# Products of the input matrix as three fp32r passes behind the adjacency square

### What does this kernel compute?

```python
def _L0_gnn_ref(x, adj_mx, alpha_train, w, d, fc_in_w, fc_in_b, vt):
    N_STEPS = 8
    SPATIAL_SCALE = 1.0
    x0 = jax.lax.stop_gradient(x)
    h = jnp.einsum('bnd,ed->bne', x, fc_in_w) + fc_in_b
    alph = jax.nn.sigmoid(alpha_train)[:, None]
    d_clamped = jnp.clip(d, 0.0, 1.0)
    w_eff = w * d_clamped @ w.T
    dt = jnp.float32(SPATIAL_SCALE / N_STEPS)

    def euler_step(h, _):
        ax = jnp.einsum('nm,bmd->bnd', adj_mx, h)
        f = alph * 0.5 * (ax - h) + h @ w_eff - h + x0
        return (h + dt * f, None)
    h, _ = jax.lax.scan(euler_step, h, None, length=N_STEPS)
    return h
h = jnp.maximum(_layernorm(x, axis=-1), 0.0)
x = x + _L0_gnn_ref(h, adj, ...)          # x (16, 512, 128), adj (512, 512)
```

### What was edited?

- The input-matrix products `fr(0)` and `fr(1)` are three fp32r passes each, with `fc` and the powers of R split in high parts (ScalarE) and low parts (GpSimd, `r_low` once ahead of and once behind the bias rows).
- `fr(0)` moves from ahead of the square to behind it; the additions of its result to C move behind the normalization, and most additions of powers 2 and higher move too, five of them to the end, behind `z_low(0)`.
- The high part of row block 0 goes from ScalarE to VectorE; ScalarE makes its row sums later in a pass of their own. For row block 0 the product with N's low part comes ahead of that with M's.
- The diagonals of row block 1 are added on VectorE, those of blocks 2 and 3 stay on GpSimd.
- The product for the bias powers moves behind `first_s`, into another bank; its scaling moves to VectorE, and its copy on ScalarE behind `x0_high(1)`.
- The load of `fc_w` is issued behind row block 1. Some waits count tiles instead of whole batches, and step 0's wait for all four blocks of the square is split by block.

```diff
...
 
-FR_READ = (11, 21)
+FR_READ = (10, 16)
 C_COMPLETE = 24
...
         R = sb("R", [P, STEPS + 1, P])
+        R_hi, R_lo = pair("R", [P, STEPS, P])
+        fc_hi, fc_lo = pair("fc", [P, P])
 
...
         ps_tp = banks("ps_tp", 2)
-        ps_step = [[ps_acc[2], ps_acc[3], ps_st[0], ps_st[1]], [ps_tp[0], ps_tp[1], ps_acc[0], ps_acc[1]]]
+        ps_step = [[ps_st[1], ps_acc[2], ps_acc[3], ps_st[0]], [ps_tp[0], ps_tp[1], ps_acc[0], ps_acc[1]]]
         ps_fr = [ps_tp[0], ps_tp[1]]
...
         ps_q = ps_step[1]
-        ps_b = ps_tp[0]
+        ps_b = ps_st[1]
         ps_z = [ps_st[0], ps_acc[0]]
...
         d_set, wTd_set, R_done, R_set, FR_done = (sem(n) for n in ("d_set", "wTd_set", "R_done", "R_set", "FR_done"))
+        fc_hi_set, fc_lo_set, R_hi_set, R_lo_set = (sem(n) for n in ("fc_hi_set", "fc_lo_set", "R_hi_set", "R_lo_set"))
+        N0_hi_set, u0_set = sem("N0_hi_set"), sem("u0_set")
         odd_chain, odd_set, odd_added, eps_set = sem("odd_chain"), sem("odd_set"), sem("odd_added"), sem("eps_set")
...
             sp.dma_start(N0_sb[:, T:], adj_row0).then_inc(row_in, 16)
-            sp.dma_start(fc_sb, fc_w).then_inc(fc_in, 16)
             for k in range(1, T - 1):
...
                 sp.dma_start(N_sb[:, k - 1, P:], adj_rows[k]).then_inc(adj_in[k], 16)
+                if k == 1:
+                    sp.dma_start(fc_sb, fc_w).then_inc(fc_in, 16)
             for b in range(NB):
...
             pool.wait_ge(diag_blocks_set, T - 1)
-            for k in range(1, T):
+            for k in range(2, T):
                 add_diag(NT_sb, k, adjT_in, NT_ready)
...
 
+            def r_low(half):
+                pool.wait_ge(R_hi_set, half + 1)
+                nc.gpsimd.tensor_tensor(R_lo[:, half * GIANT:(half + 1) * GIANT], R[:, 1 + half * GIANT:1 + (half + 1) * GIANT],
+                                        R_hi[:, half * GIANT:(half + 1) * GIANT].bitcast(F32), ALU.subtract).then_inc(R_lo_set, 1)
+
+            pool.wait_ge(fc_hi_set, 1)
+            nc.gpsimd.tensor_tensor(fc_lo[:], fc_sb, fc_hi[:].bitcast(F32), ALU.subtract).then_inc(fc_lo_set, 1)
+            r_low(0)
+
             pool.wait_ge(gate_set, 1)
...
 
-            pool.wait_ge(binomials_set, 1)
-            pool.wait_ge(b_powers_set, GIANT)
-            nc.gpsimd.tensor_tensor(b_scaled[:], b_powers[:].rearrange("p (o i) -> p o i", o=1).to_broadcast([P, 2, GIANT]),
-                                    binomials[:], ALU.mult).then_inc(b_scaled_set, 1)
+            r_low(1)
 
-            pool.wait_ge(R_set, 4)
+            pool.wait_ge(normed_sets[0], T)
             for k in ODD:
...
 
-                if k:
-                    act.wait_ge(column_copied, 1)
-                    act.wait_ge(N_ready[k], 1)
-                    rows = N_sb[:, k - 1]
-                else:
-                    act.wait_ge(N_ready[0], 1)
-                    act.wait_ge(row_in, 16)
-                    rows = N0_sb[:, T - 1:].rearrange("p t d -> p (t d)")
-                nc.scalar.activation(N_hi[:, k], rows, ACT.Copy, accum_out=u_col[:, k:k + 1]).then_inc(N_hi_set, 1)
+                act.wait_ge(column_copied, 1)
+                act.wait_ge(N_ready[k], 1)
+                nc.scalar.activation(N_hi[:, k], N_sb[:, k - 1], ACT.Copy, accum_out=u_col[:, k:k + 1]).then_inc(N_hi_set, 1)
+
+            def first_row_sums():
+
+                act.wait_ge(N_ready[0], 1)
+                act.wait_ge(row_in, 16)
+                nc.scalar.activation(B[:, 0], N0_sb[:, T - 1:].rearrange("p t d -> p (t d)"), ACT.Copy,
+                                     accum_out=u_col[:, 0:1]).then_inc(u0_set, 1)
+
+            def r_high(half):
+                act.wait_ge(R_set, 4)
+                nc.scalar.activation(R_hi[:, half * GIANT:(half + 1) * GIANT], R[:, 1 + half * GIANT:1 + (half + 1) * GIANT],
+                                     ACT.Copy).then_inc(R_hi_set, 1)
 
...
             nc.scalar.activation(MT_hi[:, 0], ps_st[0][:], ACT.Copy, scale=gate[:, 0:1]).then_inc(MT_hi_set, 1)
-            n_high(0)
             act.wait_ge(R_done, 4)
             nc.scalar.activation(R[:, 5:9, :], ps_tp[1][:], ACT.Copy).then_inc(R_set, 1)
-            for k in range(1, T):
-                mt_high(k)
-                n_high(k)
+            mt_high(1)
+            n_high(1)
+            act.wait_ge(fc_in, 16)
+            nc.scalar.activation(fc_hi[:], fc_sb, ACT.Copy).then_inc(fc_hi_set, 1)
+            r_high(0)
+            mt_high(2)
+            n_high(2)
+            r_high(1)
+            mt_high(T - 1)
+            n_high(T - 1)
+            first_row_sums()
             act.wait_ge(eps_set, 1)
...
                     act.wait_ge(rstd_set, 1)
-                ins = nc.scalar.activation(normed[:, 1, t, :], centered[:, t, :], ACT.Copy, scale=rstd[:, T + t:T + t + 1])
-            ins.then_inc(normed1_set, 1)
+                nc.scalar.activation(normed[:, 1, t, :], centered[:, t, :], ACT.Copy,
+                                     scale=rstd[:, T + t:T + t + 1]).then_inc(normed1_set, 1)
             x0_high(0)
             x0T_whole(0)
-            b_rows_whole()
             x0T_whole(1)
             x0_high(1)
+            b_rows_whole()
             l2_high(0)
...
 
-                if n:
-                    pe.wait_ge(R_set, 4)
-                else:
-                    pe.wait_ge(fc_in, 16)
-                nc.tensor.matmul(ps_fr[n][:], fc_sb, R[:, 1 + 4 * n:5 + 4 * n, :], start=True, stop=True).then_inc(FR_done, 1)
+                pe.wait_ge(fc_lo_set, 1)
+                pe.wait_ge(R_lo_set, n + 1)
+                half = slice(n * GIANT, (n + 1) * GIANT)
+                product(ps_fr[n][:], (fc_hi[:], fc_lo[:]), (R_hi[:, half], R_lo[:, half]), True, True).then_inc(FR_done, 1)
 
...
                 pe.wait_ge(MT_hi_set, k + 1)
-                pe.wait_ge(N_hi_set, k + 1)
+                if k:
+                    pe.wait_ge(N_hi_set, k)
+                else:
+                    pe.wait_ge(N0_hi_set, 1)
                 for m in range(T):
...
             def l2_low_parts(k):
-                pe.wait_ge(MT_lo_set, k + 1)
-                for m in range(T):
-                    nc.tensor.matmul(ps_acc[m][:], N_hi[:, k, m * P:(m + 1) * P], MT_lo[:, k, :], start=False, stop=False)
-                pe.wait_ge(N_lo_set, k + 1)
-                for m in range(T):
-                    nc.tensor.matmul(ps_acc[m][:], N_lo[:, k, m * P:(m + 1) * P], MT_hi[:, k, :], start=False, stop=False)
+                def by_mt_low():
+                    pe.wait_ge(MT_lo_set, k + 1)
+                    for m in range(T):
+                        nc.tensor.matmul(ps_acc[m][:], N_hi[:, k, m * P:(m + 1) * P], MT_lo[:, k, :], start=False, stop=False)
+
+                def by_n_low():
+                    pe.wait_ge(N_lo_set, k + 1)
+                    for m in range(T):
+                        nc.tensor.matmul(ps_acc[m][:], N_lo[:, k, m * P:(m + 1) * P], MT_hi[:, k, :], start=False, stop=False)
+
+                if k:
+                    by_mt_low()
+                    by_n_low()
+                else:
+                    by_n_low()
+                    by_mt_low()
 
...
             def transpose_x0(b):
-                pe.wait_ge(normed_sets[b], 1)
                 if b == 0:
...
                 for t in range(T):
+                    pe.wait_ge(normed_sets[b], t + 1)
                     ins = nc.tensor.transpose(ps_x0T[b][:, t * P:(t + 1) * P], normed[:, b, t, :], ident[:])
...
                 pe.wait_ge(C_chain, FR_READ[b])
-                if b == 0:
-                    pe.wait_ge(b_rowsT_set, 1)
                 for t in range(T):
...
                 pe.wait_ge(b_scaled_set, 1)
-                pe.wait_ge(C_chain, FR_READ[0])
+                pe.wait_ge(x0T_set, NB)
                 nc.tensor.matmul(ps_b[0:GIANT, 0:P], b_scaled[:, 0, :], ident[:], start=True, stop=True)
...
                         pe.wait_ge(S_lo_set, T * (s - 1) + m + 1)
-                    elif m == 0:
+                    else:
                         pe.wait_ge(S4_lo_set, NB)
-                        pe.wait_ge(L2T_lo_set, T)
+                        pe.wait_ge(L2T_lo_set, m + 1)
 
                 def bank_free(n):
-                    if s == 0 and n == 2:
+                    if s == 0 and n == 0:
+                        pe.wait_ge(b_rowsT_set, 1)
+                    elif s == 0 and n < T - 1:
+                        pe.wait_ge(L2T_lo_set, n + 2)
+                    elif s == 0:
                         pe.wait_ge(Z_lo_set, 1)
-                    elif s == 0 and n == 3:
-                        pe.wait_ge(x0T_set, NB)
                     elif s == 1:
...
             powers_of_r(3, 4, 1, 4)
-            fr(0)
             for k in range(T - 1):
...
                 l2_last(m)
+            fr(0)
             transpose_x0(0)
             fr(1)
-            b_power_rows()
             transpose_x0(1)
...
             first_s(1)
+            b_power_rows()
             make_z(0)
...
```

(42 more changed lines are left out.)

### What did one profiled run look like?

How to read it: one execution, slowest core, us unless ns; L and a number is a source line. 1 busy time by engine, 2 the same in 40 slices (tenths; PEclk the granted TensorE clock), 3 DMA queues, 4 the chain that set the end, 5 groups by cost and what they waited for, 6 DMA issues and landing times.

```text
span 66.4 us, 1141 instructions; the slowest of 8 cores (65.6 to 66.4 us)
## 1 busy us (share of the span) xinstructions
PE 62.8 (95%) x392; PEld 54.5 (82%) x392; DVE 47.3 (71%) x130; ACT 29.3 (44%) x62; POOL 23.5 (35%) x60
## 2 busy tenths in 40 slices
PE   5999999999999999999999999999999999999930
PEld 5977568888884898889998888888999999999920
DVE  0176799999897779999599549977755922860650
ACT  5583898077663789949860002202012600630000
POOL 4460182690018888879500004637240000000000
PEclk9999999999999999999999999999999999999999
DMA  0869999400000007500000000000000000000052
GB/s 0 151 97 268 304 312 339 112 0 0 0 5 5 2 10 131 185 0 5 0 10 0 0 0 0 0 0 0 0 0 0 0 0 10 0 0 0 31 203 83
DMA packets 2754, 3.75 MB, mean 57 GB/s; under 512 B 308, under 2 KB 1852, under 8 KB 2748
## 3 DMA queue, kind: packets, MB, share of 16 engines
q1 hardware_dynamic: 2748, 3.68, 20.5%
HBM read 3.15 MB, written 0.53 MB: 55 GB/s over the span
## 4 chain that ended last, share of the span: by engine, by line
PE 94%; DVE 1%; issue 0%
PE ps_acc L414 10%; PE ps_acc L415 10%; PE ps_acc L416 10%; PE ps_tp L414 6%; PE ps_tp L415 6%; PE ps_tp L416 6%; PE ps_acc L450 5%; PE ps_acc L420 5%; PE ps_st L415 4%; PE ps_st L416 4%; PE ps_st L414 4%; PE ps_acc L455 4%; PE ps_acc L458 4%; PE ps_tp L425 4%; PE ps_tp L494 3%; PE ps_tp L434 3%
## 5 line engine op out<-in xcount | busy, mean ns | idle before, releaser
L346 ACT ACTIVATE S_hi<-S 128x256 fp32r<-128x256 f32 x12 | 5.0, 418 | 19.6 <-DVE S L698 19.6
L415 PE MATMUL ps_acc<-S_lo,L2T_hi 128*128 128x256 f32 x32 | 9.0, 281 | 0.0
L416 PE MATMUL ps_acc<-S_hi,L2T_lo 128*128 128x256 f32 x32 | 9.0, 281 | 0.0
L414 PE MATMUL ps_acc<-S_hi,L2T_hi 128*128 128x256 f32 x32 | 9.0, 281 | 0.0
L605 DVE TENSOR_TENSOR S_lo<-S,S_hi 128x256 fp32r<-128x256 f32 (+1 forms) x14 | 6.7, 476 | 0.5 <-ACT S_hi L346 0.5
L416 PEld LDWEIGHTS ps_acc<-S_hi,L2T_lo 128*128 128x128 f32 x32 | 6.1, 191 | 0.0
L414 PEld LDWEIGHTS ps_acc<-S_hi,L2T_hi 128*128 128x128 f32 x32 | 6.0, 189 | 0.1
L415 PEld LDWEIGHTS ps_acc<-S_lo,L2T_hi 128*128 128x128 f32 x32 | 6.0, 188 | 0.0
L283 POOL TENSOR_SCALAR gated_q<-q,gate 128x256 f32<-128x256 f32 x4 | 1.9, 478 | 11.2 <-DVE q L688 11.2
L246 POOL TENSOR_TENSOR odd<-odd,odd_term 128x128 f32<-128x128 f32 x9 | 5.0, 557 | 0.7
L420 PE MATMUL ps_acc<-const-bfloat16-1.0 128*128 128x128 bf16 x36 | 4.3, 300 | 0.8 <-PEq L875 0.8
(11 more groups left out here) (157 smaller groups left out, 177.0 us busy)
## 6 DMA issues: line engine op xcount, KB each, us to landing
NT_sb<-adjT_rows SPq DMA_DIRECT2D x3, 256.0 KB, 5.6
N_sb<-adj_rows SPq DMA_DIRECT2D x3, 192.0 KB, 5.8
xs<-x_rows SPq DMA_DIRECT2D x2, 256.0 KB, 6.3
G<-b_kept SPq DMA_DIRECT2D x1, 512.0 KB, 4.7
out<-y SPq DMA_DIRECT2D x4, 128.0 KB, 1.9
N_sb<-adj_column SPq DMA_DIRECT2D x1, 256.0 KB, 4.3
N_sb<-adj_row SPq DMA_DIRECT2D x1, 192.0 KB, 4.3
cols<-columns SPq DMA_DIRECT2D x1, 67.0 KB, 2.2
```

What stands on the lines that cost most here:

```text
L346: nc.scalar.activation(S_hi[(s + 1) % 2][:, t], S[:, t], ACT.Copy).then_inc(S_hi_set, 1)
L414: nc.tensor.matmul(o, a[0], b[0], start=start, stop=False)
L415: nc.tensor.matmul(o, a[0], b[1], start=False, stop=False)
L416: return nc.tensor.matmul(o, a[1], b[0], start=False, stop=stop)
```

### What were the times without the change?

| what | value |
|---|---|
| median of 3 runs | 69.16 us (67.81 to 69.24) |
| profiled execution: its time | 68.15 us |
| profiled execution: span of the slowest core | 66.4 us (all cores 65.6 to 66.4) |
| TensorE matmul busy | 62.8 us, 95% of the span |
| VectorE busy | 47.3 us, 71% |
| ScalarE busy | 29.3 us, 44% |
| GpSimd busy | 23.5 us, 35% |
| granted TensorE clock | 1.0 on the slowest core in every slice |

### What was predicted before the run?

TensorE, busy for 95% of the span, was taken to bound the kernel. Saving 0.35 us on two products, with no wait or a few tenths, gave 68.8 us, in a range from 67.8 to 69.5.

### Did it help?

Change in run time: +4.1%.

The kernel takes 70.87 us after the change (median of 4 runs, 70.69 to 71.51). The kernel before takes 68.69 us beside it (67.81 to 69.24). The ratio is 1.0412, with a 95% interval from 1.0359 to 1.0465: 4% slower, where 0.5% faster was forecast. The ratio is taken from fast runs alone, which leaves out two of the four runs of the kernel before, those at 69.16 and 69.24 us.

A forecast was written before the change was run, and what follows sets the result against it.

The forecast's parts named there:

- the delicate term: GpSimd's work after the last diagonal, R's low part included: ends at 19.5 us, TensorE wants it at about 20.2, hardly any wait.
- The operands seem to stand that: Square's operands, due 0.86 us sooner: five fewer VectorE additions before the statistics pay for most of a high part and two diagonals.
- The blocks of C: Additions to C return behind the square, where the blocks were said to have nearly 2 us of slack.
- the saving itself: Two input-matrix products on TensorE: each 0.69 us as three fp32r passes instead of 0.86, 0.35 us saved for both.
- The other side: VectorE's statistics slow GpSimd, R's second low half lands 1.5 us late, TensorE waits: 70.3 us; slower by over 2%: 0.05.

### Why was the prediction wrong?

**The main cause.** The low parts of R are two 128x512 subtractions of 1.25 to 1.29 us on GpSimd. They hold up VectorE, which makes the operands that TensorE waits for at the end of the square. Left out, with everything else of the change in place, the kernel took 67.92 us, 0.9966 of the kernel before, where the changed kernel takes 1.0412 of it. So they carry the whole loss, 4.5% or about 3.0 us.

**The step that failed** was the account of GpSimd. The prediction called it the delicate term and then asked only when GpSimd would be done: at 19.5 us against a demand at 20.2 us, hence no wait. Its size for a subtraction, 2.0 us, was too large, and on the slowest core GpSimd was done at 18.34 us. On no core did TensorE wait for the low part of R. What was not asked is what a running GpSimd does to VectorE: that cost was put at nothing. On the slowest core an instruction on 8 columns took 0.86 us beside the first subtraction, against 0.25 in the kernel before. The low part of M's row block 3 (`MT_lo`, an operand of the square) took 1.82 us beside the second, against 0.74. GpSimd's four bias instructions came 2.1 us later than before, 1.3 of it by the first subtraction, and held up the next small instructions one by one. The profile of before had the sign: in its statistics an addition on 16 columns took 0.44 us while GpSimd still scaled bias rows, and the instructions on 8 columns behind it took 0.15 to 0.17.

**How it works.** A VectorE instruction with two inputs from SBUF waits for the end of the GpSimd instruction that runs when it starts, whatever its own size. The same subtractions were cut in four, though GpSimd was then busy for longer. On core 0 the 0.86 us fell to 0.44, the 1.82 to 0.96, and the kernel took 69.64 us (1.0218 of the time before, with an interval from 1.0149 to 1.0286). The Trainium skill (SBUF — State Buffer, section "Who interferes with whom") describes this as an exclusive lock on a port pair that the two engines share, held for a whole instruction, and taken by VectorE instructions with two SBUF inputs or in a two-port mode. By that rule, the traces agree: `MT_lo` began 0.02 us from the subtraction's start and ended 0.55 us behind its end. Its line in the timeline starts at 17.07 us, the subtraction's at 17.09, but VectorE was done with the instruction ahead of it only at 17.15. Which engine waits depends on which begins first. On the six cores where `MT_lo` began ahead of the second subtraction it took 0.96 us, and on three of them it was GpSimd that was held up, for 1.80 us instead of 1.25. An instruction with one input can be held as well: the multiplication that makes the negative mean took 0.44 us beside GpSimd instead of 0.17. The statistics instruction, also with one input, was not: eight of them took 1.63 or 1.64 us on every core of every run.

**"The operands seem to stand that"** was the second step that failed, and it needs the first. It counted five fewer additions ahead of the statistics against the new high part and diagonals, and that count was right: the statistics began at 12.44 to 13.55 us on the eight cores, and at 12.72 to 13.67 in the kernel before. The square wanted row block 3 about 0.9 us sooner, as the prediction said. On the slowest core of the kernel before, M's low part of row block 3 ended at 15.98 us and TensorE wanted it at 17.98: 2.0 us of slack. On the slowest core after, the demand came 0.9 us sooner and the statistics 0.4 us later, which left 0.7. The instructions that GpSimd held up then made it 2.5 us later, and 2.5 - 0.7 is the 1.8 us that TensorE waited. The slack was not the same everywhere: in the kernel before it lay between 0.9 and 2.2 us by core.

Put alone into the kernel before, two slightly shorter subtractions (from 1.04 us) and a small one cost only 0.67%, and TensorE's wait came mostly behind the square. With the first of the two moved 2.6 us ahead in the changed kernel, into a gap of GpSimd's, the kernel still took 1.0275 of the time before. On three cores TensorE waited there for M's low parts. On five it waited 0.6 to 1.5 us for a high part of row block 3, whose diagonals GpSimd now added behind the subtractions.

**The blocks of C** were said to have nearly 2 us of slack behind the square. That was too much: on the six cores without the long wait in the square TensorE waited 0.7 us for them, and 0.2 us on every core even with the two subtractions left out.

**The clock** was not in the sum. On the slowest core a wait of 1.82 us in the square was followed by a granted clock of 0.50, the lower of its two levels (1.2 GHz), from 19.5 to 22.5 us. Core 7 waited 1.86 us and kept 1.0. In three of the four runs the slowest core was such a one (mean clock 0.975 or 0.976), and the slowest core is the metric. With the hole partly filled by 1.0 us of small matmuls that nobody reads, the clock stayed up and the kernel took 70.24 us. That puts the clock at about 0.7 us of the loss, with 0.2 to 1.3 left open by the intervals, and the waits at 2.3. The one run in which every core kept its clock still took 70.69 us, so most of the loss doesn't need it.

**What was right:** the saving itself. A product of three passes takes 0.70 us instead of 0.86, and with the two subtractions out of VectorE's way the change comes out at 0.9966 of the time before, 0.2 us where 0.35 was forecast.

**The other side** as the prediction had it named the right pair of engines and the wrong victim. It let VectorE slow GpSimd and TensorE wait for GpSimd's product, at 70.3 us. GpSimd was slowed on some cores, but its product was never waited for; TensorE waited for VectorE's. That 70.3 lies near the 70.87 measured is luck.

### What carries over to other kernels?

Work moved to a half-idle GpSimd is not free while VectorE is busy with instructions on two SBUF inputs. Charge up to each GpSimd instruction's full length to VectorE, and compare that with the slack of what VectorE makes, not only of what GpSimd makes. If the work must run there, short instructions did less harm than one long one here. And on several cores, count what a hole in TensorE's work can do to the clock of the unluckiest.

### What did the runs show of the hardware that was not expected?

- The interference goes by instruction and not by data. On the slowest core five instructions on 8 or 16 columns took from 0.43 to 0.86 us each beside GpSimd, and 0.15 to 0.17 us where it wasn't in their way. Cutting GpSimd's two subtractions in four gave back 1.2 us of 70.87, a part of it being the clock.
- It hits both engines. GpSimd's second subtraction took 1.80 us instead of 1.25 on three cores; in quarters it took 2.69 us on core 0, where the first took 1.72.
- Which of the two engines waited differed between the cores of one execution: the same low part took 1.82 us on two cores and 0.96 on six.
- The same hole (1.82 and 1.86 us) lowered the clock of one core and not of another in one execution.
